# A Perceiver on one core: half of the key-stack transfers go from SyncE's queue to GpSimd's

## Chip, core and metric

The kernel runs on one core of one Trainium2 chip. The metric is the time of one execution in device microseconds, taken as the median of several executions. A core has five engines with queues of their own: PE (TensorE, with PEld for its weight loads), DVE (VectorE), ACT (ScalarE), POOL (GpSimd) and SP (SyncE, which computes nothing and here issues nearly all DMA transfers). The transfers of all queues are carried by the core's 16 DMA engines.

## What is computed

A two-layer Perceiver decoder works on one batch of 64 latent rows of width 128 and a context of 6272 rows of width 128. Each layer is a cross-attention to the context, a causal self-attention and a mixture of experts, each added to the residual:

```
for layer in (0, 1):
    h = layernorm(x)
    q = (h @ Wq + bq)          # 64 rows, 16 heads of 8
    k = (ctx @ Wk + bk)        # 6272 rows, 16 heads of 8; in layer 1 q and k are normalised per head
    v = (ctx @ Wv + bv)
    x = x + softmax(q k^T * 8**-0.5) v @ Wo + bo
    x = x + causal_self_attention(layernorm(x))
    x = x + mixture_of_experts(layernorm(x))     # 8 experts top 2 in layer 0, 32 experts top 1 in layer 1
```

## The kernel before

**Layout.** The context is worked on in 13 blocks of 512 keys (NB = 13; the last has 128). The 16 heads are treated in four groups of four (NG = 4, groups g = 0 to 3). The keys of all heads stand transposed in two tensors of 128 rows, `khi` and `klo`: a rounded value and the remainder of the rounding, both parts of the tensor `arena`. DVE writes the remainder block by block (L482 in layer 0, L476 in layer 1) and counts it in the semaphore `k_split`.

**Key stacks.** For the scores of one head group, PE needs a tensor of 98 rows: the group's 32 rows of `khi`, the same 32 rows again, the group's 32 rows of `klo`, and two rows of ones, which GpSimd writes once (L293). This stack is `kst`. It has two halves: groups 0 and 2 use half 0, groups 1 and 3 half 1. The function `stack(l, g, k)` (L234) fills a piece of it by three DMA transfers from `arena` to `kst`, 32 rows each (L241). The pieces k = 0 to 4 are blocks 0-1, 2-3, 4-6, 7-9 and 10-12 (the table KC), so a row of a piece has 1024, 1024, 1536, 1536 or 1152 numbers of 4 bytes. Before them the queue waits for two things: that DVE has split the blocks (`k_split`), and, from the third group on, that PE has made the scores of the group that used this half before (`scores_done`). Per layer there are 4 groups of 5 pieces of 3 transfers, 60 in all, 120 in the kernel. Each piece has a semaphore per half, `in_stack`; PE waits for it (`stack_there`) before it reads the piece's first block.

**Stages of a cross-attention.** First a maximum pass for group 0 (`max_pair`): for each block PE multiplies the queries with the stack into two PSUM banks and DVE takes the maxima (L454). In layer 0 this pass runs beside the projection of keys and values, and PE's program has block c's `max_pair` between those. Then come four phases, one for each group g: PE makes scores of group g, ACT takes the exponential (L349), PE multiplies with the values, and between these PE and DVE make the maxima of group g + 1 (`max_slot`, L448), from the other half of the stack. The maxima of group g + 1 are spread evenly over the phase of group g.

**The queues around the change.** SP has its transfers written out by hand (function `_(sp)`): weights, five pieces of the context, and then, in layer 0, the pieces of groups 0 and 1 interleaved, group 1 two pieces behind (`ahead = 2`). Weights for layer 1 follow (`raw1`, `rows`, `small1`), the pieces of groups 2 and 3, the weights `late`, the pieces of groups 0 and 1 of layer 1, two loads of expert weights, groups 2 and 3, and the last loads. GpSimd does little: it sets the ones of the values (L289), waits for the queries (`q_ready`), sets the two rows of ones of both stack halves (L293), waits for the end of layer 0's cross-attention, clears a tensor (L296), and multiplies 13 blocks in layer 1 (L301).

PE's program names all go through one helper, `one` (L717), so its rows are told apart by tiles: `ps<-kst,qst` is a maximum, `ps<-qst,kst` a score, `ps<-w,arena` a value projection of layer 0 and `ps<-small,arena` one of layer 1.

Of the kernel before, what the change touches and what calls it, by code (L numbers as in the profile page):

```python
# [4 lines left out]
F32 = mybir.dt.float32  # L5
# [8 lines left out]
S = 6272  # L14
H = 16
DH = D // H
NG = 4
HG = H // NG
GC = HG * DH
# [3 lines left out]
NB = -(-NT // BT)  # L23
CW = BT * P
# [11 lines left out]
KC = [(0, 2), (2, 4), (4, 7), (7, 10), (10, NB)]  # L36
# [61 lines left out]
def width(c):  # L98
    return min(CW, S - c * CW)
# [16 lines left out]
def words(pack):  # L116
    return sum(w for _, _, w in PACKS[pack])
NEAR = (3 * S - words("tail1")) // EW
assert (E1 - NEAR) * EW <= words("first") + words("early") + words("late")
def perceiver(nc, ctxT, packs, experts, out):  # L120
    with ExitStack() as ctx:
        def sb(name, shape, dt=F32):
            return ctx.enter_context(nc.sbuf_tensor(name, shape, dt))
        def sem(name):
            return ctx.enter_context(nc.semaphore(name))
        ps = ctx.enter_context(nc.psum_tensor("ps", [P, 8, 512], F32))
        arena = sb("arena", [P, 3 * S])
        ctx_sb, khi, klo = arena[:, 0:S], arena[:, S:2 * S], arena[:, 2 * S:3 * S]
        kst = sb("kst", [P, 2, S], F32R)
# [57 lines left out]
        in_stack = [[sem(f"in_stack{s}{k}") for k in range(len(KC))] for s in range(2)]  # L187
# [6 lines left out]
        k_split = sem("k_split")  # L194
# [11 lines left out]
        scores_done = sem("scores_done")  # L206
# [15 lines left out]
        def ev(name):  # L222
            if name not in once:
                once[name] = sem(name)
            return once[name]
        block = ctx.enter_context(nc.Block())
        @block.sync
        def _(sp):
            def load(pack):
                t, at = base[pack]  # L230
                rmax = max(r for _, r, _ in PACKS[pack])
                sp.dma_start(t[0:rmax, at:at + words(pack)], packs[pack][0:rmax, :]).then_inc(in_pack[pack], 16)
            def stack(l, g, k):
                G = NG * l + g  # L234
                b0, b1 = KC[k]
                a, b = b0 * CW, min(b1 * CW, S)
                sp.wait_ge(k_split, l * NB + min(b1, NB))
                if G >= 2:
                    sp.wait_ge(scores_done, NB * (G - 2) + b1)
                for r, src in ((0, khi), (1, khi), (2, klo)):  # L240
                    sp.dma_start(kst[r * GC:(r + 1) * GC, G % 2, a:b].bitcast(F32),  # L241
                                 src[g * GC:(g + 1) * GC, a:b]).then_inc(in_stack[G % 2][k], 16)
            def load_experts(i, e0, e1):
                t, at = (arena, e0 * EW) if e0 < NEAR else (w0, (e0 - NEAR) * EW)
                sp.dma_start(t[:, at:at + (e1 - e0) * EW], experts[:, e0 * EW:e1 * EW]).then_inc(in_exp[i], 16)
            def ctx_piece(i):
                a, b = CTX_PIECES[i], CTX_PIECES[i + 1]
                sp.dma_start(ctx_sb[:, a:b], ctxT[:, a:b]).then_inc(in_ctx[i], 16)
            load("first")
            for i in range(len(in_ctx)):  # L250
                ctx_piece(i)
                if i == 0:
                    load("early")
            ahead = 2
            for k in range(len(KC) + ahead):
                if k < len(KC):
                    stack(0, 0, k)
                if k >= ahead:
                    stack(0, 1, k - ahead)
            load("raw1")  # L260
            load("rows")
            load("small1")
            for g in (2, 3):
                for k in range(len(KC)):
                    stack(0, g, k)
            sp.wait_ge(ev("l1_weights"), 1)
            load("late")
            for g in range(2):
                for k in range(len(KC)):
                    stack(1, g, k)  # L270
            sp.wait_ge(ev("ffn0_y"), 1)
            load_experts(1, NEAR, E1)
            sp.wait_ge(v_set, 2 * NB)
            first = S // EW
            load_experts(0, 0, first)
            for g in (2, 3):
                for k in range(len(KC)):
                    stack(1, g, k)
            for s in range(2):
                for k in range(len(KC)):  # L280
                    sp.wait_ge(in_stack[s][k], 48 * 4)
            load("tail1")
            load_experts(2, first, NEAR)
            sp.wait_ge(ev("out_ready"), 1)
            sp.dma_start(out, x).then_inc(out_stored, 16)
            sp.wait_ge(out_stored, 16)
        @block.gpsimd
        def _(pool):
            nc.gpsimd.memset(vaug[:, :, :, DH], 1.0).then_inc(v_ones, 1)  # L289
            pool.wait_ge(v_ones, 1)  # L290
            pool.wait_ge(q_ready, 1)
            for s in range(2):
                nc.gpsimd.memset(kst[QROWS:KROWS, s, :].bitcast(F32), 1.0).then_inc(ones_set, 1)  # L293
                pool.wait_ge(ones_set, s + 1)
            pool.wait_ge(av_done, NG * NB)
            nc.gpsimd.memset(flat[:, 0:1024], 0.0).then_inc(ev("qbd_zero"), 1)  # L296
            pool.wait_ge(ev("qbd_zero"), 1)
            for c in range(NB):
                a, b = c * CW, c * CW + width(c)
                pool.wait_ge(k_rstd, c + 1)  # L300
                nc.gpsimd.tensor_tensor(klo[:, a:b], klo[:, a:b], khi[:, a:b], ALU.mult).then_inc(k_scaled, 1)  # L301
        @block.scalar
        def _(act):
            n = [0]
# [110 lines left out]
        def _(dve):  # L415
# [46 lines left out]

            def copy_acc(G):
                dve.wait_ge(av_done, NB * (G + 1))
                if G >= 1:
                    dve.wait_ge(o_ready, G)
                V.tensor_copy(avsb[:, :], ps[:, 6, 0:GQ]).then_inc(acc_copied, 1)  # L467
# [669 lines left out]
```

## Time and profile before

| | us |
|---|---|
| median of 3 runs | 339.64 (339.09 to 343.82) |
| the profiled execution: its own time | 340.86 |
| its span in the trace | 339.1 |
| PE busy in the span | 305.1 (90%) |
| DVE busy | 219.2 (65%) |
| ACT busy | 169.4 (50%) |
| POOL busy | 29.6 (9%) |

The span runs from the first to the last instruction; 1.8 us of the execution's own time lie outside it. Layer 0's projections and maximum pass take the span to about 43 us, its four phases to about 126, the rest of layer 0 to 188, layer 1's maximum pass to 208, its phases to 290, and its self-attention and experts to the end. Issuing a DMA does not count as busy, so SP has no row there. "SPq" and "POOL" in the rows further down are SyncE's queue and GpSimd; a time in a row counts from the span's start.

### The profile page before, as it was taken

The numbers are of one execution on the slowest core, as the hardware profiler recorded it, in microseconds if no ns is written. First come the engines' busy times: TensorE is split into PE (matmuls) and PEld (weight loads), VectorE is DVE, ScalarE is ACT, GpSimd is POOL, SyncE is SP. The second block draws the span as 40 slices with busy tenths as digits, with TensorE's granted clock in tenths as the row PEclk, the third lists the DMA queues.
The fourth block names the chain that finished last, engine by engine and source line by source line (L and its number), as shares of the span: only waits on it lengthen the run. The fifth ranks groups of instructions, "written<-read, shape, count | busy, mean of one in ns | idle before, by whom it ended". The sixth has DMA issues, their size and how long they took to land.

```text
span 339.1 us, 7441 instructions
## 1 busy us (share of the span) xinstructions
PE 305.1 (90%) x3154; PEld 224.2 (66%) x3154; DVE 219.2 (65%) x451; ACT 169.4 (50%) x224; POOL 29.6 (9%) x21
## 2 busy tenths in 40 slices
PE   4998899999999998998768797999999999988976
PEld 2567667778777774555247675877878777556855
DVE  2689768787884102763995798888888500647771
ACT  2454336666465768594964133655656585012000
POOL 2660000000000011331350000000000000000000
PEclk9999959999999999997989799999999999999979
DMA  7777955546200450202033999994479600000000
GB/s 250 261 160 164 200 150 116 124 96 130 67 2 2 183 218 0 49 0 49 0 70 70 201 242 452 303 210 103 102 215 350 297 2 3 0 2 1 2 0 6
DMA packets 8113, 41.11 MB, mean 121 GB/s; under 512 B 2192, under 2 KB 2512, under 8 KB 7568
## 3 DMA queue, kind: packets, MB, share of 16 engines
q1 hardware_dynamic: 7936, 40.32, 42.4%
q8 instruction: 25, 0.41, 0.5%
q10 hardware_dynamic: 144, 0.31, 0.3%
q14 instruction: 8, 0.07, 0.1%
HBM read 21.32 MB, written 0.03 MB: 63 GB/s over the span
## 4 chain that ended last, share of the span: by engine, by line
PE 70%; DVE 17%; ACT 7%; DMA 2%; issue 2%; SPq 0%; POOL 0%; ACTq 0%; DVEq 0%
PE ps L717 69%; DVE mx L454 3%; ACT prob L349 2%; DVE arena L476 2%; DVE arena L473 2%; DVE mx L448 1%; DMA arena<-in_ctxT 1%; DVE arena L482 1%; ACT arena L329 1%; DMA kst<-arena 1%; ACT arena L331 1%; PE ps L868 0%; DVE prob L525 0%; ACT arena L320 0%; DVE prob L597 0%
## 5 line engine op out<-in xcount | busy, mean ns | idle before, releaser
L349 ACT ACTIVATE prob<-ps 128x1024 f32<-128x1024 f32 (+1 forms) x104 | 101.3, 977 | 63.6 <-PE ps L717 62.4
L448 DVE TENSOR_REDUCE mx<-ps 128x1 f32<-128x512 f32 (+1 forms) x156 | 95.4, 656 | 24.8 <-PE ps L717 24.4
L717 PE MATMUL ps<-kst,qst 96*128 96x512 f32 (+1 forms) x208 | 79.2, 437 | 6.3 <-DVE qst L436 3.0
L717 PE MATMUL ps<-qst,kst 98*128 98x256 f32 x392 | 67.9, 295 | 2.9 <-DVE qst L443 2.1
L717 PEld LDWEIGHTS ps<-qst,kst 98*128 98x128 f32 x392 | 58.7, 193 | 13.0 <-ACT prob L349 2.9
L717 PE MATMUL ps<-prob,vaug 128*18 128x128 f32 x1568 | 57.7, 275 | 0.0
L717 PEld LDWEIGHTS ps<-kst,qst 96*128 96x128 f32 x208 | 36.3, 195 | 22.1 <-issue 8.8
L717 PEld LDWEIGHTS ps<-prob,vaug 128*18 128x18 f32 x1568 | 41.6, 98 | 10.4 <-ACT prob L349 5.8
L454 DVE TENSOR_REDUCE mx<-ps 128x2 f32<-128x1024 f32 (+1 forms) x26 | 29.2, 1159 | 2.6 <-PE ps L717 2.1
L314 ACT ACTIVATE vaug<-ps 128x512 f32<-128x512 f32 (+1 forms) x26 | 14.7, 573 | 25.7 <-PE ps L717 25.6
L467 DVE COPY avsb<-ps 128x256 f32<-128x256 f32 x8 | 3.4, 420 | 31.5 <-PE ps L717 31.5
L717 PE MATMUL ps<-arena,w 128*128 128x512 f32 (+1 forms) x26 | 15.4, 696 | 4.9 <-DMA arena<-in_ctxT 4.7
L301 POOL TENSOR_TENSOR arena<-arena 128x512 f32<-128x512 f32 (+1 forms) x13 | 16.3, 1259 | 33.8 <-ACT arena L338 33.8
L717 PE MATMUL ps<-arena,consts 128*128 128x512 f32 (+1 forms) x26 | 13.4, 596 | 4.6 <-ACT arena L331 4.6
L717 PE MATMUL ps<-arena,vaug 128*64 128x256 f32 (+1 forms) x184 | 16.8, 347 | 0.7 <-DVE vaug L706 0.5
L717 PEld LDWEIGHTS ps<-arena,vaug 128*64 128x64 f32 x184 | 14.0, 150 | 3.5 <-DVE vaug L706 1.0
L717 PEld LDWEIGHTS ps<-small,arena 128*128 128x128 f32 x98 | 13.9, 209 | 1.2 <-issue 0.3
L717 PEld LDWEIGHTS ps<-w,arena 128*128 128x128 f32 x98 | 12.9, 194 | 2.3 <-issue 1.5
L717 PE MATMUL ps<-small,arena 128*128 128x128 f32 x98 | 14.4, 295 | 0.0
L717 PE MATMUL ps<-arena,wk1c 128*128 128x512 f32 (+1 forms) x26 | 13.9, 626 | 0.0
L320 ACT ACTIVATE arena<-ps,w 128x512 fp32r<-128x512 f32 (+1 forms) x13 | 8.6, 663 | 9.8 <-PE ps L717 9.8
L717 PE MATMUL ps<-consts 128*128 128x256 f32 (+1 forms) x46 | 13.4, 418 | 0.0
(188 smaller groups left out, 278.9 us busy)
## 6 DMA issues: line engine op xcount, KB each, us to landing
kst<-arena SPq DMA_DIRECT2D x48, 192.0 KB, 3.3
kst<-arena SPq DMA_DIRECT2D x48, 128.0 KB, 2.5
arena<-in_experts SPq DMA_DIRECT2D x1, 5760.0 KB, 19.9
kst<-arena SPq DMA_DIRECT2D x24, 144.0 KB, 2.6
w<-in_experts SPq DMA_DIRECT2D x1, 3456.0 KB, 10.9
w<-in_late SPq DMA_DIRECT2D x1, 3284.5 KB, 11.7
arena<-in_experts SPq DMA_DIRECT2D x1, 3072.0 KB, 15.2
arena<-in_ctxT SPq DMA_DIRECT2D x2, 768.0 KB, 8.1
```

The costliest lines, as they stand in the source:

```text
L301: nc.gpsimd.tensor_tensor(klo[:, a:b], klo[:, a:b], khi[:, a:b], ALU.mult).then_inc(k_scaled, 1)
L314: nc.scalar.activation(vaug[:, BT * c:BT * c + k, :, 0:DH], ps[:, v_bank(l, c), 0:k * D].rearrange("p (t h d) -> p t h d", t=k, h=H), ACT. ...
L320: nc.scalar.activation(khi[:, a:b].bitcast(F32R), ps[:, c % 2, 0:width(c)], ACT.Identity, bias=view["bk0"]).then_inc(k_full, 1)
L329: nc.scalar.activation(klo[:, a:b], ps[:, c % 2, 0:width(c)], ACT.Identity, bias=bk1g[:, 0:1], scale=view["kgb"][:, 0:1])
L331: nc.scalar.activation(khi[:, a:b], ps[:, c % 2, 0:width(c)], ACT.Square, bias=bk1c[:, 0:1]).then_inc(k_sq, 1)
L349: nc.scalar.activation(prob[:, B % PROBS, 0:w], ps[:, b0:b0 + 2, :].rearrange("p a b -> p (a b)")[:, 0:w], ACT.Exp, scale=XSCALE).then_inc ...
L448: V.reduce_max(mx[:, p, k:k + 1], ps[:, bnk, 0:width(k)], AX).then_inc(max_read, 1)
L454: V.tensor_reduce(mx[:, :, k], ps[:, b0:b0 + 2, 0:width(k)], AX, ALU.max).then_inc(max_read, 1)
L467: V.tensor_copy(avsb[:, :], ps[:, 6, 0:GQ]).then_inc(acc_copied, 1)
L473: V.tensor_scalar(khi[:, a:b].bitcast(F32R), klo[:, a:b], view["kgb"][:, 1:2], None, ALU.add).then_inc(k_full, 1)
L476: V.scalar_tensor_tensor(klo[:, a:b], klo[:, a:b], view["kgb"][:, 1:2], khi[:, a:b], ALU.add, ALU.subtract).then_inc(k_split, 1)
L717: return mm(out_, lhsT, rhs, start=start, stop=stop, skip_group_check=True)
```

## The change

`stack` becomes a function of all queues and takes the queue as its first argument; what it waits for, moves and counts is the same. SP issues groups 0 and 2 of both layers, GpSimd groups 1 and 3. On GpSimd those of layer 0 stand behind the rows of ones and ahead of the wait for the end of layer 0's cross-attention, those of layer 1 behind its 13 multiplications. The interleaving on SP falls away.

```diff
+        def stack(queue, l, g, k):
+            G = NG * l + g
...
+            for r, src in ((0, khi), (1, khi), (2, klo)):
+                queue.dma_start(kst[r * GC:(r + 1) * GC, G % 2, a:b].bitcast(F32),
+                                src[g * GC:(g + 1) * GC, a:b]).then_inc(in_stack[G % 2][k], 16)
         @block.sync
...
-            ahead = 2
-            for k in range(len(KC) + ahead):
-                if k < len(KC):
-                    stack(0, 0, k)
-                if k >= ahead:
-                    stack(0, 1, k - ahead)
+            for k in range(len(KC)):
+                stack(sp, 0, 0, k)
             load("raw1")
...
-            for g in (2, 3):
-                for k in range(len(KC)):
-                    stack(0, g, k)
+            for k in range(len(KC)):
+                stack(sp, 0, 2, k)
             sp.wait_ge(ev("l1_weights"), 1)
             load("late")
-            for g in range(2):
-                for k in range(len(KC)):
-                    stack(1, g, k)
+            for k in range(len(KC)):
+                stack(sp, 1, 0, k)
             sp.wait_ge(ev("ffn0_y"), 1)
             load_experts(1, NEAR, E1)
...
-            for g in (2, 3):
-                for k in range(len(KC)):
-                    stack(1, g, k)
+            for k in range(len(KC)):
+                stack(sp, 1, 2, k)
...
         @block.gpsimd
...
                 pool.wait_ge(ones_set, s + 1)
+            for g in (1, 3):
+                for k in range(len(KC)):
+                    stack(pool, 0, g, k)
             pool.wait_ge(av_done, NG * NB)
...
+            for g in (1, 3):
+                for k in range(len(KC)):
+                    stack(pool, 1, g, k)
```

The first place is SyncE's queue in layer 0, from the last piece of the context to the weights of layer 1. Before, it holds the transfers of groups 0 and 1; a row's width tells the piece (1024: 0 and 1, 1536: 2 and 3, 1152: 4):

```order
L248 DMA arena<-in_ctxT 128x1664
L241 DMA kst<-arena 32x1024 x6
L241 DMA kst<-arena 32x1536 x3
L241 DMA kst<-arena 32x1024 x3
L241 DMA kst<-arena 32x1536 x3
L241 DMA kst<-arena 32x1024 x3
L241 DMA kst<-arena 32x1152 x3
L241 DMA kst<-arena 32x1536 x6
L241 DMA kst<-arena 32x1152 x3
L232 DMA w<-in_raw 128x773
```

After the change, the same stretch of SyncE's queue:

```order
L248 DMA arena<-in_ctxT 128x1664
L235 DMA kst<-arena 32x1024 x6
L235 DMA kst<-arena 32x1536 x6
L235 DMA kst<-arena 32x1152 x3
L242 DMA w<-in_raw 128x773
L242 DMA rows<-in_rows 64x1024
```

Fifteen of the thirty transfers are gone, and the weights of layer 1 stand right behind piece 4 of group 0.

The second place is GpSimd's program from the rows of ones to its first transfer of layer 1. After the change it reads:

```order
L286 MEMSET kst 2x6272 x2
L235 DMA kst<-arena 32x1024 x6
L235 DMA kst<-arena 32x1536 x6
L235 DMA kst<-arena 32x1152 x3
L235 DMA kst<-arena 32x1024 x6
L235 DMA kst<-arena 32x1536 x6
L235 DMA kst<-arena 32x1152 x3
L292 MEMSET prob 128x1024
L297 ISA
L297 TENSOR_TENSOR arena<-arena 128x512 x12
L297 TENSOR_TENSOR arena<-arena 128x128
L235 DMA kst<-arena 32x1024 x6
```

Before, there was no transfer on this engine: the memset of `prob` followed the memsets of `kst`, and the last multiplication ended the program. Nothing moves on PE, DVE and ACT.

## Rows read from the trace of the kernel before

**Rows 1.** Waits: who waited for whom; us in total, times, longest us.
```profile
PE ps L717 <- DMA kst<-arena: 1.6, 2, 1.1
...
SPq L241 <- DVE arena L482: 14.1, 5, 7.9
```

**Rows 2.** Chain that ended last, 30 to 63 us: start, us, what.
```profile
30.69 0.55 SPq L241
...
31.91 2.89 DMA kst<-arena
...
43.05 19.54 PE ps L717 x212
```

**Rows 3.** Timeline of DVE, 24 to 31 us: start, us, instruction.
```profile
24.94 0.75 DVE L482 SCALAR_TENSOR_TENSOR arena<-ps,w,arena 128x512 f32<-128x512 f32 x1 [0.34 <-ACT arena L320]
...
30.32 0.34 DVE L482 SCALAR_TENSOR_TENSOR arena<-ps,w,arena 128x128 f32<-128x128 f32 x1
```

**Rows 4.** Timeline of SP's queue at 24 to 27 us; then tile kst, ns min/median/max.
```profile
25.72 2.98 SPq L241 DMA_DIRECT2D kst<-arena  x3
...
L241 SPq DMA_DIRECT2D kst<-arena x120: 507/592/1947, 12.3 to 248.2; - x120
```

**Rows 5.** Windows: stretch, length, busy of five engines, PEclk, DMA share, GB/s.
```profile
24.00:26.60 2.60, 2.60 (x14) 1.91 (x13) 2.26 (x3) 1.38 (x2) 0.00 (x0) 1.00 0.53 107
26.60:30.00 3.40, 3.19 (x19) 2.18 (x17) 3.40 (x5) 2.14 (x4) 0.00 (x0) 1.00 0.82 177
30.00:34.20 4.20, 3.29 (x22) 2.84 (x22) 4.08 (x5) 0.86 (x2) 0.00 (x0) 1.00 0.93 203
```

**Rows 6.** Timeline of PE, 30 to 36 us; idle before and its releaser in brackets.
```profile
30.91 0.73 PE L717 MATMUL ps<-kst,qst 96*128 96x512 f32 x2 [1.12 <-DMA kst<-arena]
...
32.29 0.72 PE L717 MATMUL ps<-kst,qst 96*128 96x512 f32 x2
...
33.66 0.72 PE L717 MATMUL ps<-kst,qst 96*128 96x512 f32 x2
...
34.84 0.74 PE L717 MATMUL ps<-kst,qst 96*128 96x512 f32 x2 [0.47 <-DMA kst<-arena]
```

**Rows 7.** Timeline of GpSimd.
```profile
11.51 10.71 POOL L293 MEMSET kst<- 2x6272 f32 x2 [9.28 <-DVE qst L436]
...
151.21 1.44 POOL L301 TENSOR_TENSOR arena<-arena 128x512 f32<-128x512 f32 x1 [1.22 <-ACT arena L338]
153.69 1.27 POOL L301 TENSOR_TENSOR arena<-arena 128x512 f32<-128x512 f32 x1 [1.04 <-ACT arena L338]
...
174.91 1.86 POOL L301 TENSOR_TENSOR arena<-arena 128x512 f32<-128x512 f32 x2 [0.47 <-ACT arena L338]
```

**Rows 8.** Timeline of PE, layer 1's maximum pass, 186 to 202 us.
```profile
188.60 1.21 PE L717 MATMUL ps<-kst,qst 96*128 96x512 f32 x4 [2.96 <-DVE qst L436]
...
191.00 1.20 PE L717 MATMUL ps<-kst,qst 96*128 96x512 f32 x2
...
193.43 1.17 PE L717 MATMUL ps<-kst,qst 96*128 96x512 f32 x4
...
200.53 1.46 PE L717 MATMUL ps<-kst,qst 96*128 96x512 f32 x4
```

**Rows 9.** Windows again, for the clock (the column after five busy times).
```profile
190.00:193.00 3.00, 3.00 (x14) 2.81 (x13) 2.50 (x3) 0.60 (x1) 0.00 (x0) 0.50 0.96 219
...
43.40:50.00 6.60, 6.60 (x35) 4.79 (x34) 4.46 (x7) 3.08 (x3) 0.00 (x0) 0.50 0.55 142
```

**Rows 10.** Timeline of DVE in layer 1, 150 to 189 us.
```profile
151.44 1.50 DVE L473 TENSOR_SCALAR arena<-arena,consts 128x512 fp32r<-128x512 f32 x1
...
183.94 0.47 DVE L473 TENSOR_SCALAR arena<-arena,consts 128x512 fp32r<-128x512 f32 x1
...
187.41 1.14 DVE L436 TENSOR_SCALAR qst<-prob,consts 96x256 fp32r<-96x256 f32 x4
```

**Rows 11.** Timeline of SP's queue in layer 1, 182 to 190 us.
```profile
185.82 4.33 SPq L241 DMA_DIRECT2D kst<-arena  x7
```

More of the change, by code:

```diff
@@ L226, in perceiver @@
         block = ctx.enter_context(nc.Block())
+        def stack(queue, l, g, k):
+            G = NG * l + g
+            b0, b1 = KC[k]
+            a, b = b0 * CW, min(b1 * CW, S)
+            queue.wait_ge(k_split, l * NB + min(b1, NB))
+            if G >= 2:
+                queue.wait_ge(scores_done, NB * (G - 2) + b1)
+            for r, src in ((0, khi), (1, khi), (2, klo)):
+                queue.dma_start(kst[r * GC:(r + 1) * GC, G % 2, a:b].bitcast(F32),
+                                src[g * GC:(g + 1) * GC, a:b]).then_inc(in_stack[G % 2][k], 16)
         @block.sync
@@ L232, in load @@
                 sp.dma_start(t[0:rmax, at:at + words(pack)], packs[pack][0:rmax, :]).then_inc(in_pack[pack], 16)
[L233 to L242, printed above, removed]
             def load_experts(i, e0, e1):
```

## The prediction

> **What bounds the kernel now.** I read the page's busy times first (PE 90%), then the waits, the chain, and the stretch around the change in the timeline and the windows. PE sets the pace nearly everywhere, so a stack transfer matters only where PE stands waiting for one. The waits name two such places in the whole span, 1.6 us in sum, both in layer 0 [rows 1]. The timeline shows them: before block 7 of the maximum pass (1.12 us, piece 3 of group 0, at 30.91) and before block 10 (0.47 us, piece 4, at 34.84) [rows 6]. Piece 4 is in the chain that ended last: two issues from 30.69, a transfer from 31.91, then PE at 34.84 [rows 2]. The four phases that follow are a solid run of PE in the chain (19.54 us for the first) [rows 2], and nothing waits for a stack there.
>
> Was SP's queue late with these pieces? DVE splits block 9 until 24.94 + 0.75 = 25.69, and SP issues piece 3 at 25.72 [rows 3, 4]. DVE splits block 12 until 30.32 + 0.34 = 30.66, and the issue that stands in the chain begins at 30.69 [rows 2, 3]. So the queue is free when the data is ready, both times within 0.03 us, and SP's waits say the same: it waited 14.1 us for the splits [rows 1]. What PE waits for is three issues of 0.59 us each [rows 4], the moving, and the end of the transfer. Piece 3 is 3 x 32 x 1536 x 4 B = 590 kB. The window 26.60 to 30.00 moved 177 GB/s x 3.4 us = 602 kB at 0.82 of the DMA engines' time [rows 5], so the piece moved there and PE had it 0.9 us later. At 0.93 the engines carry 203 GB/s [rows 5]: these copies fill them at about 200 GB/s. Before, at 24.00 to 26.60, the engines are only 0.53 busy [rows 5].
>
> **The change part by part.** *Taken from SP:* 60 issues, 15 for each of groups 1 and 3 in both layers, 60 x 0.59 = 35 us of SP's issue time [rows 4]. I cost this at 0, since SP was ready at each of the two issues that PE waits for, and the rest are not waited for. The weights for layer 1 go out up to 15 x 0.59 = 9 us earlier; they are first read in the last phase of layer 0.
>
> *Put on GpSimd, layer 0, group 1.* GpSimd is in its memsets until 11.51 + 10.71 = 22.22 [rows 7]. By then blocks 0 to 6 are split, so it issues nine transfers in a row, then piece 3 (ready at 25.69) and piece 4 (30.66). The trace has no transfer issued by GpSimd. Bounds for one issue: SP's shortest, 0.51 us [rows 4], and a memset of these rows, 10.71 / 2 = 5.3 us [rows 7]. I take the nearest rows, SP's 0.59 and GpSimd's multiplication, 1.27 us [rows 4, 7]. Piece 0 of group 1 is 393 kB: at 0.59 us a transfer that asks for 222 GB/s, at 1.27 us for 103 GB/s; pieces 2 and 3 ask for half as much again. Both ends are at least half of what the engines carry, so from about 24 us on GpSimd's queue always has work, while before the change the order on SP held group 1 behind group 0.
>
> *What this does to group 0.* With work in both queues I give each half, 100 GB/s. Piece 3 starts at 26.6 as before and now needs 5.9 us instead of 3.4: 32.5, and with the 0.9 us after it PE starts block 7 at 33.4 instead of 30.91. Piece 4 (442 kB) follows on SP's queue from 32.5 and needs 4.4 us: 36.9, and with 0.7 us PE starts block 10 at 37.6 instead of 34.84. Blocks 7 to 9 take PE 34.84 - 0.47 - 30.91 = 3.5 us, 36.9, so piece 4 is last: +2.8 us. Were GpSimd's share a third, piece 3 would move at 133 GB/s in 4.4 us, block 7 would start at 31.9, and after 3.5 us block 10 at 35.4, +0.5 (piece 4 is there at 35.0); were it two thirds, piece 3 would take 8.8 us and piece 4 6.6: block 10 at 42.7, +7.9, an end that supposes GpSimd never short of work. Bounds for this term: 0 and 7.9, taken 2.8.
>
> The Trainium skill, "DMA: Bandwidth & Descriptors", section "Issuing engines are not separate DMA queues", says that transfers of all issuing engines run on the same 16 DMA engines and interleave, so that a second issuer saves issue time only. Its section "Queues, rings and completion order" has each DMA engine go round its queues packet by packet, which would give the half. By this rule the sum is the one above; by the rows alone, which show one queue at a time, any share is open.
>
> *The clock.* PE would now stand from 30.91 - 1.12 = 29.79 to 33.4, 3.6 us. In layer 1 it stood 2.96 us before 188.60 [rows 8], and then had 0.50 of the clock (1.2 instead of 2.4 GHz) for over 3 us from 190; after 43.40 it had it for 6.6 us [rows 9]. At 0.50 a block of the pass takes 193.43 - 191.00 = 2.43 us [rows 8], at 1.00 33.66 - 32.29 = 1.37 us [rows 6]: +1.06. A slow stretch of 3.4 us holds 1.4 blocks, +1.5; one of 6.6 us 2.7 blocks, +2.9. Blocks 7 to 9 then end at 38.4 to 39.8 instead of 36.9, past the 37.6 of piece 4: +0.8 to +2.2 beyond the 2.8. Taken +1.5 (0 if the clock holds). That PE's slow stretch at 43.40 goes is possible too, and would give back up to half of 6.6 us; nothing in the rows speaks for it, as the idle before it stays.
>
> *Group 1, later.* 15 issues of at most 1.27 us are out by 22.22 + 19 = 41.3. The last piece is first read at block 10's turn of the first phase, about 43.05 + 19.54 x 9/13 = 56.6 [rows 2]. So 0. From some 2.1 us an issue it would come late, by 6 us at 2.5.
>
> *Group 3 of layer 0.* GpSimd now waits for scores of group 1, until about 84 us. Behind it on its queue stand the memset of `prob` and the multiplications, which before waited to about 126 us: 0.
>
> *Layer 1.* GpSimd's multiplications end at 174.91 + 1.86 = 176.77 [rows 7]; group 1's pieces follow, with the last at the split of block 12, when SP issues piece 4 of group 0 (185.82) [rows 11]. At half rate its 442 kB take 4.4 us instead of 2.2, which puts it some 2 us later, while PE reads its block 10 only in the row at 200.53 [rows 8]: 0. The expert weights go out earlier and are read at the end: 0. GpSimd issues, however, beside DVE's last steps to the queries of layer 1 (183.94 to 188.55) [rows 10], which PE waits for [rows 8]; taken 0, bounded in rival C.
>
> Sum: +2.8 + 1.5 = +4.3 us on the profiled execution's 340.86, 345.2. The median of the runs is 1.2 below that execution, so 339.64 + 4.3 = 343.9. A measurement of this kernel tells about 2%, 6.8 us, from no change.
>
> **Rivals.** *B, the second queue does not bite:* GpSimd's transfers fill the half-empty stretch 24.00 to 26.60 and then take a third or less. For it: that gap [rows 5]. Against: GpSimd asks for at least 103 GB/s in the rows' prices. Then +0.2 to +0.5: 340.0.
>
> *C, GpSimd's issuing stops DVE.* The multiplication of GpSimd from 151.21 to 152.65 met DVE's L473, which took 1.50 us instead of 0.47 [rows 7, 10]; so an instruction of one can hold the other. Twelve issues from 176.77 reach 183.94 if one takes 0.60 us or more. From there to 188.55 DVE has eight instructions of this kind (L473 twice, L621, L432, L436 four times), in a chain that ends in PE's 2.96 us wait. If each meets half an issue of 1.27 us, 8 x 0.64 = 5.1 us: 343.9 + 5.1 = 349.0, slower by over 2%. It decides from 2.5 us on. Against it: issuing need not read or write through what a multiplication does, and no row shows it; 0 is its other end.
>
> The Trainium skill, "SBUF — State Buffer", section "Who interferes with whom", says that GpSimd and certain VectorE instructions share a port pair held for a whole instruction, and that a DMA issued by GpSimd needs it to write descriptors. By that rule C happens, and DVE could also delay the transfers; the L473 row agrees for a multiplication, no row here shows it for a transfer.
>
> *D, faster:* the queue was the limit after all. Then at most all waits for stacks go, 1.6 us [rows 1]: 338.0. Against it stand the two 0.03 us.
>
> **How the numbers follow.** Forecast A 0.55, B 0.20, C 0.20, D 0.05. Predicted 343.9. The range reaches below B to 338.8 and above C to 350.8 (A with the longer slow clock is 344.6). Faster by over 2% would need more than D: 0.01. Slower by over 2% is C and 0.08 of A (a share over a half, or two slow stretches of the clock): 0.28. The rest, 0.71, is within 2%.
>
> **What would show it.** In the changed profile: SP's issues of group 0 at the same times; PE at block 7 at 33 to 34 and at block 10 at 37 to 38, each waiting for `kst`; a DMA share near 1.0 from 24 to 40 us; a clock under 1.00 between 33 and 41; phases unchanged in length. The forecast is wrong if block 10 starts by 35.5 (B), if the L473 or L436 rows at 184 to 189 us are longer than 0.47 and 0.29 us each (C), or if PE waits for half 1 of the stack in a phase (an issue over 2.1 us).

## The result: 2.7% slower

The changed kernel takes 350.67 us (median of 10 runs, 346.34 to 354.82) against 339.56 us for the kernel before (338.42 to 344.94). The ratio is 1.027, 95% interval 1.022 to 1.033: slower, and by more than the 343.9 us that were predicted. Executions of both kernels fall into a faster and a slower group, and the ratio compares the faster ones alone (348.2 against 339.0 us in the mean, 9.2 us more), while the profiled execution of the changed kernel (352.28 us, span 350.5 us) is of its slower group and 11.4 us over the span of before.

Read in the order of the prediction, the waits of the changed kernel come first (who waited for whom; us in total, times, longest us):

```profile
PEld ps L716 <- DMA kst<-arena: 9.1, 1, 9.1
PE ps L716 <- DMA kst<-arena: 8.7, 1, 8.7
POOL kst L235 <- PE ps L716: 112.6, 10, 47.0
```

PE waited for a stack 1.6 us in two places before [rows 1]; now it waits 8.7 us in one. GpSimd's 112.6 us cost nothing: that is its waiting for scores, as forecast. The chain of the changed kernel, 25 to 95 us (start, us, what), has the place:

```profile
25.02 0.51 SPq L235
...
25.57 1.02 SPq L235
...
26.64 11.08 DMA kst<-arena
...
51.21 21.02 PE ps L716 x212
73.42 19.83 PE ps L716 x276
```

SP issues piece 3 of group 0 as early as before, but from the end of its issues to its landing it takes 11.08 us. The first scores begin at 51.21 instead of 43.05 [rows 2], 8.16 us later. The first phase is 1.5 us longer: it has half clock from 52 to 62 us, where the kernel before has it from 43 to 50. The second takes 19.83 us in both. The other 1.7 us of the 11.4 come after layer 0's phases, 1.25 of them in the first phase of layer 1 (16.66 us in the chain instead of 15.41). PE's timeline in the changed kernel shows how the 8.16 us are made up (idle before in brackets):

```profile
37.76 1.22 PE L716 MATMUL ps<-kst,qst 96*128 96x512 f32 x2 [8.68 <-DMA kst<-arena]
...
40.34 1.20 PE L716 MATMUL ps<-kst,qst 96*128 96x512 f32 x2
...
42.37 1.27 PE L716 MATMUL ps<-kst,qst 96*128 96x512 f32 x4
```

Block 7 starts at 37.76 instead of 30.91 [rows 6]: 6.85 us. From there to the first scores it is 13.45 us instead of 12.14: 1.31 us more, though the wait of 0.47 us for piece 4 [rows 6] is gone. So 1.8 us go to a slower clock, which the windows show (stretch, length, busy of PE, PEld, DVE, ACT and POOL, granted clock, DMA share, GB/s):

```profile
26.00:30.00 4.00, 3.08 (x18) 2.07 (x16) 4.00 (x7) 2.15 (x4) 2.41 (x5) 1.00 0.98 205
30.00:34.00 4.00, 0.00 (x0) 0.00 (x0) 1.09 (x1) 0.00 (x0) 1.46 (x3) 0.70 1.01 201
34.00:38.00 4.00, 0.24 (x1) 0.24 (x2) 0.00 (x0) 0.00 (x0) 0.00 (x0) 0.50 0.97 197
38.00:42.00 4.00, 4.00 (x16) 3.61 (x17) 1.65 (x2) 0.60 (x1) 0.00 (x0) 0.52 0.95 211
```

The DMA engines are full from 26 to 42 us, at the 200 GB/s of rows 5. PE does nothing from 29.08 us (37.76 - 8.68) to 37.76, the clock falls to 0.50 (1.2 GHz) while it stands, and it is still there at 38 to 42 us, where PE works again.

Whose bytes fill the engines? The DMA view of the changed kernel for 26 to 30 us, then 30 to 34, then 34 to 38 (queue: packets, MB, share of the 16 engines; q0 is GpSimd's queue, q1 SyncE's):

```profile
q0 software_dynamic: 183, 0.60, 71.7%
q1 hardware_dynamic: 49, 0.20, 24.5%
...
q0 software_dynamic: 150, 0.61, 77.7%
q1 hardware_dynamic: 47, 0.19, 23.2%
...
q0 software_dynamic: 156, 0.56, 70.6%
q1 hardware_dynamic: 54, 0.22, 26.6%
```

In twelve microseconds SP's queue moved 0.61 of 2.38 MB, a quarter, 51 GB/s. Piece 3 is 0.59 MB; that is the 11 us. GpSimd's queue moved 1.77 MB of group 1, which PE does not read before 48.87 us, where its first maxima of that group begin.

### The profile page after: what moved, and what is told of

Its sections match the earlier page's. It is cut to its first block, busy times and chain, and to the rows that moved or that the text cites. A ratio compares the mean times of both kernels' runs of the same rounds, so it can differ in the third digit from the quotient of the medians.

```text
span 350.5 us, 7441 instructions
## 1 busy us (share of the span) xinstructions
PE 309.2 (88%) x3154; PEld 228.2 (65%) x3154; DVE 219.6 (63%) x451; ACT 169.4 (48%) x224; POOL 59.0 (17%) x81
## 4 chain that ended last, share of the span: by engine, by line
PE 70%; DVE 16%; ACT 7%; DMA 4%; issue 2%; SPq 1%; POOL 0%; ACTq 0%; DVEq 0%
PE ps L716 69%; DMA kst<-arena 3%; ACT prob L348 2%; DVE mx L453 2%; DVE arena L475 2%; DVE arena L472 2%; DVE mx L447 1%; DMA arena<-in_ctxT 1%; ACT arena L328 1%; ACT arena L330 1%; SPq L235 0%; PE ps L867 0%; DVE arena L481 0%; DVE vaug L705 0%; DVE prob L524 0%
## 5 line engine op out<-in xcount | busy, mean ns | idle before, releaser
L716 PE MATMUL ps<-kst,qst 96*128 96x512 f32 (+1 forms) x208 | 81.5, 450 | 13.4 <-DMA kst<-arena 8.7
L716 PE MATMUL ps<-qst,kst 98*128 98x256 f32 x392 | 69.0, 299 | 2.9 <-DVE qst L442 2.1
L716 PEld LDWEIGHTS ps<-qst,kst 98*128 98x128 f32 x392 | 59.9, 197 | 13.2 <-ACT prob L348 2.9
L716 PE MATMUL ps<-prob,vaug 128*18 128x128 f32 x1568 | 58.5, 278 | 0.0
L716 PEld LDWEIGHTS ps<-kst,qst 96*128 96x128 f32 x208 | 37.3, 200 | 28.9 <-DMA kst<-arena 9.1
L235 POOL DMA_DIRECT2D kst<-arena x60 | 29.5, 499 | 118.0 <-PE ps L716 112.6
L453 DVE TENSOR_REDUCE mx<-ps 128x2 f32<-128x1024 f32 (+1 forms) x26 | 29.2, 1159 | 11.7 <-PE ps L716 11.6
L716 PEld LDWEIGHTS ps<-w,arena 128*128 128x128 f32 x98 | 13.9, 207 | 2.0 <-issue 1.1
L716 PE MATMUL ps<-w,arena 128*128 128x128 f32 x98 | 13.9, 291 | 0.0
```

What stands on the lines that cost most here:

```text
L235: queue.dma_start(kst[r * GC:(r + 1) * GC, G % 2, a:b].bitcast(F32), src[g * GC:(g + 1) * GC, a:b]).then_inc(in_stack[G % 2][k], 16)
L453: V.tensor_reduce(mx[:, :, k], ps[:, b0:b0 + 2, 0:width(k)], AX, ALU.max).then_inc(max_read, 1)
L716: return mm(out_, lhsT, rhs, start=start, stop=stop, skip_group_check=True)
```

## The experiments

Two theories stood at first: **S**, that group 1's first fifteen transfers share the DMA engines with group 0's and take the larger part; and **G**, that transfers issued by GpSimd are slow or costly in themselves. Later the question was whose the larger part is, and why.

**1. GpSimd's transfers, but later.** GpSimd waits until piece 4 of group 0 has landed (each piece counts 48):

```diff
+            pool.wait_ge(in_stack[0][len(KC) - 1], 48)
             for g in (1, 3):
```

> GpSimd waits until piece 4 of group 0 has landed in layer 0 (in_stack[0][4] at 48) before it issues group 1; all else as changed. Theory S (share: while GpSimd's queue is full, the DMA engines give it about three quarters, and SyncE's pieces 3 and 4 of group 0 come late): PE's wait before block 7 falls from 8.7 to about 1 us, the maximum pass ends as before the change, ratio 0.995 to 1.005. Theory G (a transfer issued by GpSimd costs in itself, through its issuing or its descriptors, wherever it stands): ratio stays above 1.015. Theory K (the clock alone): as S.

Measured: 339.36 us, ratio 0.999 (0.995 to 1.003). PE's timeline:

```profile
31.54 0.73 PE L717 MATMUL ps<-kst,qst 96*128 96x512 f32 x2 [1.40 <-DMA kst<-arena]
```

And its chain, with piece 3 from the end of its issues to its landing:

```profile
27.26 4.24 DMA kst<-arena
```

All sixty transfers are still GpSimd's, piece 3 takes 4.24 us where it took 11.08, and the loss is gone. G falls; it is the overlap in time. SP is rid of the same sixty issues as in the changed kernel, yet PE still waits 1.40 us for piece 3: SP's issuing was not the limit.

**2. Only group 1 of layer 0 on GpSimd**, fifteen transfers, the other 45 back on SP:

```diff
-            for g in (1, 3):
-                for k in range(len(KC)):
-                    stack(pool, 0, g, k)
+            for k in range(len(KC)):
+                stack(pool, 0, 1, k)
...
```

> Only the fifteen transfers of layer 0's group 1 go through GpSimd, with a semaphore of their own; the other forty-five moved ones go back to SyncE. Theory S: the whole loss stays, ratio 1.02 to 1.03, PE waits 8 to 9 us before block 7. Theory G: a quarter of the loss, ratio 1.005 to 1.01.

Measured: 346.50, 346.57, 352.30 and 353.05 us, where the kernel before has 336.36 to 345.42 in 19 runs. The chain of this kernel (its 346.57 us execution):

```profile
27.61 10.67 DMA kst<-arena
...
52.05 1.00 PE ps L716 x5
...
70.41 19.80 PE ps L716 x276
```

Block 7 starts at 38.32, the first scores at 52.05. These fifteen transfers carry the loss. The rows show one thing more. The first scores come 9.0 us later than before, but the span (344.8 us) is only 5.7 us longer: from the first scores to the second phase it is 18.36 us here, 20.72 in the kernel before and 22.21 in the changed one, because that phase's half-clock stretch is absent here, about 7 us long in the kernel before and 10 us in the changed one. So the span of one profile does not price the change; the start of the first scores is the closer measure.

**3. The reverse:** group 1 of layer 0 on SP as before, interleaved, the other 45 transfers on GpSimd.

```diff
-            for g in (1, 3):
-                for k in range(len(KC)):
-                    stack(pool, 0, g, k)
+            for k in range(len(KC)):
+                stack(pool, 0, 3, k)
...
```

> Layer 0's group 1 goes back to SyncE, interleaved two pieces behind group 0 as before, with a semaphore of its own; the other forty-five stay on GpSimd. Theory S: ratio 0.995 to 1.005; in layer 1 piece 4 of group 0 lands about 5 us later than before but still ahead of PE. Theory G: three quarters of the loss, 1.015 to 1.02.

Measured: 339.92 us, ratio 1.002 (0.997 to 1.007), block 7 at 30.83. Groups 3, 5 and 7 on GpSimd's queue (counted over both layers) cost and bring nothing that the interval shows. (In its profile the first scores begin at 44.04, 1.0 us later than before, after a stretch at half clock, and the first phase is 2.4 us shorter.)

**4. The clock taken out.** PE runs sixteen dummy products (`keep_busy`) before block 7, so that it doesn't stand:

```diff
+                if c == 7:
+                    pe.wait_ge(k_split, NB)
+                    keep_busy(16)
```

> As changed, but PE waits for the last split of layer 0 and then runs 16 idle matmuls (about 0.42 us each, 6.7 us, added work) before block 7, so that it does not stand still while it would wait for piece 3. Theory S with a cost of the clock: PE starts block 7 at the same 37 to 38 us but at full clock; the granted clock is 1.00 from 31 to 42 us; 1 to 3 us faster than the changed kernel, ratio 1.012 to 1.022. If the clock cost nothing: ratio 1.027 as changed.

Measured: 347.36 us, ratio 1.025 (1.009 to 1.042). The windows:

```profile
30.00:34.00 4.00, 3.07 (x15) 2.40 (x14) 2.35 (x3) 0.54 (x2) 1.46 (x3) 1.00 1.00 200
34.00:38.00 4.00, 4.00 (x20) 3.49 (x19) 0.00 (x0) 0.00 (x0) 0.00 (x0) 1.00 0.97 198
```

PE's timeline:

```profile
38.15 0.81 PE L716 MATMUL ps<-kst,qst 96*128 96x512 f32 x2
```

The clock holds, yet block 7 starts at 38.15 and the first scores at 50.14, against 51.21 in the changed kernel. The dummy products themselves last until block 7, so its start alone proves nothing; but the last transfer of piece 3, issued at 28.51, took 9.1 us to its landing, 37.6. So the transfer is as late as in the changed kernel (37.72), and the products cost half a microsecond. From block 7 to the first scores it is 11.99 us instead of 13.45. So the clock is 1 to 2 us of the loss and the transfer the rest. The forecast of the ratio missed; with four runs its interval can't tell this kernel from the changed one.

**5. GpSimd with one piece in flight:** it issues a piece of group 1 when its previous one has landed, so that at most three of its transfers wait.

```diff
             for k in range(len(KC)):
+                if k:
+                    pool.wait_ge(in_stack[1][k - 1], 48)
                 stack(pool, 0, 1, k)
...
```

> As changed, but in layer 0 GpSimd issues a piece of group 1 only when its piece before has landed, so that at most three of its transfers are under way. If the share goes by how many transfers a queue has under way (theory D), SyncE gets about half from 26 us on, PE starts block 7 at 31.5 to 33 us, ratio 1.003 to 1.012. If GpSimd's queue gets three quarters whenever it has anything (theory Q), it still has gaps of about 2 us between pieces, in which SyncE moves alone: block 7 at 33 to 35, ratio 1.01 to 1.018.

Measured: 341.76 us, ratio 1.005 (1.000 to 1.010), block 7 at 32.38. The DMA view at 28 to 30 us, then 30 to 32:

```profile
q0 software_dynamic: 79, 0.26, 64.3%
q1 hardware_dynamic: 35, 0.11, 26.1%
...
q1 hardware_dynamic: 65, 0.28, 64.4%
q0 software_dynamic: 65, 0.14, 32.5%
```

Mixed: the time and block 7 are what a share by the number waiting (D) would give, but at 28 to 30 us, where both queues have work, GpSimd's three transfers still get 70% of the bytes. At 30 to 32 us its transfers run out (GpSimd issues its next at 32.45, when the piece before has landed) and SP gets two thirds; over the four microseconds the two come out even. So D's number came out without its mechanism being shown.

**6. Group 1 through ScalarE's queue** instead of GpSimd's (one run; the ACT engine pays 9 us for issuing, so its time of 348.55 us says nothing).

```diff
+                if c == 3:
+                    for k in range(3):
+                        stack(act, 0, 1, k)
...
```

> Layer 0's group 1 is issued by ScalarE's queue instead of GpSimd's: pieces 0 to 2 behind its conversion of key block 9 (from about 25 us, nine issues of 0.6 us in a row), pieces 3 and 4 behind its last value block; a semaphore of their own; the rest as changed. It delays ScalarE's next key blocks by about 5 us, so only the shares and piece 3 are read. If the three quarters belong to GpSimd's queue alone (theory Q), the two queues move about equal parts while both have work, and piece 3 lands 5 to 7 us after its last issue. If they belong to whichever queue has more under way (theory D), ScalarE's queue takes two thirds or more, and piece 3 lands 8 us or more after its last issue.

Measured, the DMA view at 26 to 30 us (q10 is ScalarE's queue):

```profile
q1 hardware_dynamic: 109, 0.47, 56.9%
q10 hardware_dynamic: 152, 0.39, 44.5%
```

Here SP gets its half and a little more. The unequal sharing is not one of any second queue; it comes with GpSimd's (experiment 10 has the two pairs with equal transfers).

**7. Two pieces early, the rest late:** GpSimd issues pieces 0 and 1 of group 1 at once, into the half-empty stretch of rows 5, and goes on after piece 4 of group 0.

```diff
+                    if g == 1 and k == 2:
+                        pool.wait_ge(in_stack[0][len(KC) - 1], 48)
                     stack(pool, 0, g, k)
```

> As changed, but GpSimd issues only pieces 0 and 1 of group 1 at once (0.79 MB, six transfers from 22.5 us) and waits for piece 4 of group 0 before the rest. Theory S: about half of the 0.79 MB has moved when piece 3 begins at 26.6 us; what is left delays piece 3 by 1 to 2 us: block 7 at 32 to 33 us, and the time between e1_late and the changed kernel, 340 to 342 us in the steadier runs.

Measured: 339.19 us in one run, block 7 at 31.39, a little earlier than expected. A delay by these six transfers isn't shown: block 7 starts at 30.79 to 31.54 in the profiles of experiments 1, 3, 11 and 12 and of the kernel before, where none of GpSimd's moves beside group 0.

**8. Finer pieces** (experiment 1 with seven pieces instead of five):

```diff
-KC = [(0, 2), (2, 4), (4, 7), (7, 10), (10, NB)]
+KC = [(0, 2), (2, 4), (4, 6), (6, 8), (8, 10), (10, 12), (12, NB)]
```

> As e1_late, with seven pieces instead of five (blocks 0-1, 2-3, 4-5, 6-7, 8-9, 10-11, 12), which SyncE's queue now has issue time for. PE's two waits for stacks in layer 0, 1.4 to 1.6 us in sum before, fall to under 0.5: ratio 0.993 to 0.998, if the granted clock comes out alike. If the issues (21 of 0.6 us) make it late: over 1.00.

Measured: 342.79 us, ratio 1.003 (0.997 to 1.008): 0.993 to 0.998 was expected. PE's waits for group 0 go (block 7 at 30.85 waits for DVE), but a wait of 1.07 us for group 1 comes in their place at 40.91, and the first scores stay at 43.23.

**9. The roles changed:** GpSimd issues only pieces 3 and 4 of group 0, SP pieces 0 to 2 and then group 1, and everything later.

```diff
-            for k in range(len(KC)):
-                stack(pool, 0, 1, k)
+            for k in range(3, len(KC)):
+                stack(pool, 0, 0, k)
...
```

> The roles of the two queues in layer 0 change places: GpSimd issues only pieces 3 and 4 of group 0 (six transfers), SyncE issues pieces 0 to 2 of group 0 and then all of group 1, everything later is on SyncE as before the change. SyncE now has the long row of transfers at hand while GpSimd has at most three. Theory Q (bytes go to GpSimd's queue, three quarters of them, whatever stands in the other): piece 3 is there by about 31, PE at block 7 by 31.5 and at block 10 by 35.8 us, 26 to 30 us shows GpSimd's queue ahead while its transfers last, ratio 0.99 to 1.005. Rival W (the queue with more transfers waiting gets more): SyncE's queue has some 70% of the bytes from 26 us, piece 3 takes over 8 us, block 7 at 35 or later, ratio 1.015 or more. An even split would put block 7 at 32.5 to 33.5.

Measured: 346.19 us, ratio 1.013 (1.007 to 1.020), block 7 at 35.62: W's place for block 7, a ratio between the two. The DMA view at 27 to 30 us, then 30 to 34:

```profile
q1 hardware_dynamic: 157, 0.58, 97.8%
...
q0 software_dynamic: 126, 0.57, 69.9%
q1 hardware_dynamic: 71, 0.23, 28.6%
```

GpSimd issues piece 3 at 27.02, but for three microseconds not a byte of it moves, while SP's queue, already under way, has the engines to itself. Then GpSimd's has 70%. So there are two things: a late start of the queue that comes second, and after that the larger part for GpSimd's. About 1 us of the three is GpSimd's own: in stage 3 of experiment 10, where the engines are free, it issues at 48.56 and its first bytes move after 49.6. That the rest is spent behind what SP had already handed in is argued, not shown.

**10. The two queues alone.** A kernel that leaves out the whole computation and only copies, twelve transfers of 192 kB on each of two queues, in four stages (one run). The core of it:

```diff
+            for k in range(N):
+                r, c = k % 4, k // 4
+                queue.dma_start(to[32 * r:32 * r + 32, c * W:(c + 1) * W],
+                                src[row:row + 32, :]).then_inc((rest if k else first)[name], 16)
```

> The disputed thing by itself: a kernel that leaves the whole computation out (its output is the input x) and only copies 32 x 1536 words from one place of SBUF to another, 12 copies of 192 kB on each of two queues, in four stages one after the other: 1 SyncE and GpSimd start together; 2 GpSimd starts when SyncE's first copy has landed; 3 SyncE starts when GpSimd's first has landed; 4 SyncE and ScalarE start together. Read: bytes of each queue per microsecond while both have work. Theory Q (GpSimd's queue is favoured by the engines): in stages 1, 2 and 3 alike it moves about three quarters of the bytes. Rival F (who is first keeps the engines, the later queue gets in between): in stage 2 SyncE's queue has the larger part and in stage 3 GpSimd's. Rival H (equal turns): half each in all stages. Stage 4, all: half each.

Measured, the DMA view while both queues have work, in the order of the stages: 5 to 20 us, 30 to 44, 53 to 62 and 73 to 94:

```profile
q0 software_dynamic: 567, 2.35, 67.3%
q1 hardware_dynamic: 315, 1.25, 34.9%
...
q0 software_dynamic: 540, 2.26, 68.5%
q1 hardware_dynamic: 271, 1.08, 31.3%
...
q0 software_dynamic: 407, 1.64, 83.3%
q1 hardware_dynamic: 108, 0.47, 18.0%
...
q10 hardware_dynamic: 559, 2.35, 52.2%
q1 hardware_dynamic: 554, 2.26, 50.9%
```

GpSimd's queue moves 65% of the bytes when both start together, 68% when SP was first and 78% when GpSimd was first; SyncE and ScalarE share equally. (The last stretch is nearly the whole stage, in which each queue moves its 2.36 MB anyhow; but in every 2 us from 75 to 93 us either queue moves 0.20 to 0.23 MB, once 0.24.) F and H fall for GpSimd's queue. Q holds in kind; its three quarters are nearer to two thirds unless GpSimd has a start, as it has in the changed kernel.

**11 and 12. The wait before the first phase.** The runs of the kernel before spread by some 8 us (336.75 to 345.33 in sixteen), and the profiles above differ in the half-clock stretch of the first phase. PE stands 1.08 us before its first scores; two dummy products fill that, once on top of experiment 1 and once in the kernel before:

```diff
                 for s in range(EARLY_SLOTS):
                     max_slot(l, s)
+                keep_busy(2)
```

> The kernel of e1_late (GpSimd's group 1 begins after group 0 has landed) with two more dummy products on PE ahead of each layer's first phase, in the wait of about 1.1 us that PE has there. If that wait is what brings the stretch at half clock at 43 to 50 us, the stretch goes or shrinks to 3.4 us, the first phase is 1 to 2.5 us shorter, ratio 0.993 to 0.998. If the wait before block 7 or the even earlier ones bring it, the clock is as before, and the ratio is 0.998 to 1.004.

> The kernel of before, all stacks on SyncE, with the two dummy products of e9_busy ahead of each layer's first phase. If these products alone keep the clock, the profile has no stretch at half clock at 43 to 50 us, and the ratio is that of e9_busy, 0.995 to 0.999. If the clock there is a matter of chance from run to run, the ratio is 0.998 to 1.003 and the profile may show the stretch.

Measured: 338.27 us, ratio 0.997 (0.994 to 1.000, not clear of no change), on top of experiment 1; 337.50 us (336.1 to 339.08 in twelve runs), ratio 0.995 (0.991 to 0.999), in the kernel before. The windows of the latter, where rows 9 have 0.50:

```profile
43.00:50.00 7.00, 6.68 (x59) 4.95 (x63) 6.00 (x10) 4.09 (x4) 0.00 (x0) 1.00 0.61 158
```

Its second phase begins at 61.33, in the kernel before at 63.77: 2.4 us. One profile would not show that the products did it, since those of experiments 2 and 3 have no such stretch without them; the runs do: none of the 24 with the products is above 340 us, and 17 of the 33 of the kernel before beside them are. Of the kernels tried, this one has the lowest median, but its interval overlaps that of experiment 1 with the products; it has all stacks on SP. Whether it is the filled wait or PE's added work as such that keeps the clock was not told apart.

## Why the prediction was wrong

The mechanism of the forecast (A) is the one that happened: group 0's pieces shared the DMA engines with group 1's, and PE waited. The size of one term was off, and with it the forecast that the change would stay within 2%.

- **The step that failed** is "With work in both queues I give each half, 100 GB/s". The rows of before showed one queue at a time, and the prediction said that any share was open; between the bounds 0 and 7.9 it then took the half, 2.8. SP's share was a quarter: 590 kB at 51 GB/s are 11.6 us, 11.08 in the chain, where 5.9 were forecast. Block 7 came at 37.76 instead of the forecast 33.4, 6.85 us late instead of 2.5. The end at "two thirds" lay nearer, and its proviso, GpSimd never short of work, was met until some 39 us; but that its block 10 (42.7) agrees with the row at 42.37, which holds blocks 9 and 10, is luck: it was reckoned with a wait for piece 4, while in the trace block 7's delay and the slow clock make up that time.
- By the rule of the Trainium skill, "DMA: Bandwidth & Descriptors", section "Queues, rings and completion order", that engines go round the queues that they have work for, packet by packet, the half was expected. The runs agree for SyncE and ScalarE (2.26 and 2.35 MB in stage 4 of experiment 10) and don't for SyncE beside GpSimd (1.25 against 2.35 MB in stage 1), so for the time of a transfer the measurement decides. Whether the engines had work of SyncE's all that time is another matter (last section).
- **Piece 4** was to be the last that PE waits for. It was not: PE never waits for it, because the 6.85 us that block 7 lost gave it time (its last transfer landed at 42.0).
- **The clock** was right in kind and size: +1.5 was taken, 1.8 us are in the pass, and experiment 4 takes out 1 to 2 us. The longer first phase, 1.5 us in this execution, was not in the sum. That the slow stretch after the first scores can go, for which the prediction saw nothing in the rows, is what the execution of experiment 2 shows (2.4 us less than before).
- **GpSimd's issue price** was taken as 0.59 to 1.27 us. It is below both, and below the lower bound of 0.51; tile `kst` in the changed kernel (ns min/median/max):

```profile
L235 SPq DMA_DIRECT2D kst<-arena x60: 507/592/2628, 12.2 to 237.8; - x60
L235 POOL DMA_DIRECT2D kst<-arena x60: 492/492/632, 22.5 to 259.1; - x60
```

- "Taken from SP: 0" holds for what the saved issues bring (experiment 1, with all sixty saved: 0.999). That SP's issues of group 0 would come at the same times holds for the start of piece 3 only: while the engines are full, an issue of SP takes up to 2.63 us.
- **Group 3 of layer 0 and the moved groups of layer 1: 0** holds (experiment 3). The maximum pass of layer 1 has no wait for a stack, as forecast.
- **Rival B** (the second queue doesn't bite) falls with the 8.68 us wait. **D** (faster) falls with experiment 1: with SP's queue relieved and nothing in its way, PE still waits 1.40 us for piece 3.
- **Rival C** (GpSimd's issuing stops DVE) falls. Twelve issues run from 186.34 to 192.26, three more from 195.55 to 197.14. DVE beside the twelve and then beside the three, in the changed kernel's timeline:

```profile
186.87 0.47 DVE L472 TENSOR_SCALAR arena<-arena,consts 128x512 fp32r<-128x512 f32 x1
...
195.66 0.41 DVE L620 TENSOR_SCALAR prob<-prob,consts 96x256 f32<-96x256 f32 x1
196.11 0.29 DVE L431 CAST prob<-prob 96x256 fp32r<-96x256 f32 x1
196.43 0.41 DVE L432 TENSOR_TENSOR prob<-prob 32x256 fp32r<-32x256 f32 x1
196.88 1.15 DVE L435 TENSOR_SCALAR qst<-prob,consts 96x256 fp32r<-96x256 f32 x4
```

L472 takes the 0.47 us and the four L435 1.15 us where they took 0.47 and 1.14 [rows 10], and the three others were as short before (0.41, 0.29 and 0.41 us at 186.20 to 186.96). At 0.49 us an issue the twelve end before DVE's steps to the queries; C needed 0.60 us for them to reach so far. The rule of the Trainium skill, "SBUF — State Buffer", section "Who interferes with whom", that a DMA issued by GpSimd needs the port pair that it shares with DVE, could make these instructions longer; no row here shows it.

## What to carry to other kernels

In this kernel a second queue was not only a second issuer: it took away the order in which the transfers were handed in. Before moving transfers that are needed late to another queue, look at whether the DMA engines are full at the time of transfers that are needed early; if they are, keep both on one queue, or hold the late ones back by a wait (experiment 1, ratio 0.999). Where an unknown share decides, carry the end that is unfavourable to the transfers that PE waits for, or measure two queues by themselves first.

## What the runs showed that was not expected

- While both queues had work, GpSimd's moved 65 to 78% of the bytes of equal transfers and SyncE's the rest (experiment 10); between SyncE's and ScalarE's queues it was even. It doesn't come evenly. The changed kernel's DMA view for 32 to 35 us, then 35 to 37:

```profile
q0 software_dynamic: 139, 0.57, 97.8%
q1 hardware_dynamic: 3, 0.01, 1.0%
...
q0 software_dynamic: 57, 0.21, 50.4%
q1 hardware_dynamic: 46, 0.19, 45.1%
```

  Piece 3 is three transfers of 0.197 MB, and SyncE's queue moves 0.19 MB at 27 to 29 us, 0.19 at 30 to 32 and 0.19 at 35 to 37, beside 0.19, 0.23 and 0.21 MB of GpSimd's; between these stretches it moves next to nothing. So the quarter is about one half while a transfer of SyncE's moves, and pauses of up to 3 us between its transfers. Why it pauses is open. SP's issues stretch in such times (up to 2.57 us in experiment 10, GpSimd's are 0.49 us in the median and at most 0.62), which would fit transfers of SP that are let in one after the other, but no run tried that.
- A queue that begins while another is under way can stand for 3 us (experiment 9); in stage 2 of experiment 10 GpSimd's first bytes moved 1.6 to 1.9 us after its issue at 28.39, and in stage 3, on free engines, about 1 us after it.
- Two dummy products of 1.14 us in all, ahead of the first phase, brought a ratio of 0.995 (some 1.6 us) and narrowed the runs to 336.1 to 339.08 us, against 336.75 to 345.33 without them.
